# Macaron block (FFN, gated scan, FFN): new call order on four engines, a bank table for PSUM, zero matmuls placed in TensorE's gaps

## What was changed

No arithmetic is changed. (1) A table gives each product of each run or block its own PSUM bank out of all eight; the old waits for banks in the functions go, and waits for the banks' readers stand in TensorE's list instead. (2) The lists of calls of TensorE, ScalarE, VectorE and GpSimd have a new order, all through; ScalarE has one more load of a table of functions in its list. (3) The zero matmuls stand in seven groups of 48, 8, 35, 15, 48, 12 and 23 (189 in all) at other places. The core of the diff, with the lists around the start of the second FFN:

```diff
...
-        L1B, TB, ZB, AB, PG = banks[0:2], banks[2:4], banks[4:6], banks[6], banks[7]
-        def px(r):
-            return AB if r < BLOCKS else TB[0]
-        SCAN = {"z": (AB, AB, PG, PG), "ar": (AB,) + 3 * (L1B[0],), "ai": (AB,) + 3 * (L1B[1],), "k": 4 * (AB,),
-                "v": (AB, AB, TB[1], TB[1]), "g": 4 * (ZB[0],), "q": 4 * (ZB[1],), "o": 4 * (AB,)}
+        AT = {
+            "x": (4, 4, 6, 5, 0, 4),
+            "gate": (0, 3, 7, 3, 1, 3),
+            "wtr": (7, 2, 3, 7, 1, 0),
+            "shift": (1, 1, 3, 2, 4, 2),
+            "rows": (1,),
+            "l1": ((2, 5, 4, 0), (1, 3, 2, 0), (5, 0, 1, 6), (4, 3, 1, 4), (3, 1, 6, 7), (6, 7, 3, 5)),
+            "h": ((0, 6, 5, 6), (3, 7, 2, 0), (3, 0, 2, 6), (5, 4, 5, 6), (2, 3, 4, 5), (5, 0, 1, 3)),
+            "l2": ((1, 4, 3, 0), (4, 5, 3, 7), (5, 0, 6, 2), (7, 5, 2, 1), (0, 2, 1, 1), (6, 5, 1, 3)),
+            "z": (6, 1, 4, 5),
+            "ar": (2, 1, 7, 7),
+            "ai": (0, 0, 3, 4),
+            "k": (7, 6, 4, 3),
+            "v": (2, 2, 3, 5),
+            "g": (5, 7),
+            "q": (0, 2),
+            "o": (5, 4),
+        }
+        def bank_of(what, r, n=None):
+            at = AT[what][r]
+            return banks[at if n is None else at[n]]
         def scan_bank(n, b):
-            return SCAN[n][b]
+            return bank_of(n, b - FIRST_OWN if n in ("g", "q", "o") else b)
...
-        def keep_busy(pe, bank):
-            for _ in range(8):
+        def keep_busy(pe, bank, n=8):
+            for _ in range(n):
                 pe.matmul(bank[:, 0:PT], zeros[:, 0:P], zeros[:], start=True, stop=True, skip_group_check=True)
         def warm_setup(pe, i):
             if i == 0:
                 pe.wait_ge(consts, 10)
-            keep_busy(pe, ZB[1])
-        def warm_scan(pe, i):
-            if i == 0:
-                pe.wait_ge(S["relu"], 8 * BLOCKS)
-            keep_busy(pe, TB[0])
-        def warm_second(pe, i):
-            if i == 0:
-                pe.wait_ge(A["xadd"], BLOCKS - FIRST_OWN)
-            keep_busy(pe, AB)
+            keep_busy(pe, bank_of("rows", 0))
+        def warm(pe, bank, n):
+            keep_busy(pe, banks[bank], n)
...
                 pe.wait_ge(S["xT"], r + 1)
             if r == 0:
                 pe.wait_ge(w_ready[0][eh], 2 * KT)
-            if r == BLOCKS and n == 0:
-                pe.wait_ge(A["flip"], BLOCKS)
-            if r == BLOCKS and n == 1:
-                pe.wait_ge(A["ai_sq"], BLOCKS)
-            after(pe, S[("norm01", "norm23")[eh]], r * 4 + 2 * j)
-            bank, at = L1B[eh], slice(eh * BANK, (eh + 1) * BANK)
+            bank, at = bank_of("l1", r, n), slice(eh * BANK, (eh + 1) * BANK)
             for k in range(KT):
...
             mix_on_pool(pool, 2, 1)
-            mix_on_pool(pool, 3, 0)
             turn_back(pool, 0)
             norm2(pool, 1)
+            denominator(pool, 1)
+            mix_on_pool(pool, 3, 0)
             norm2(pool, 2)
-            denominator(pool, 1)
             half_turns(pool, 2)
             turn_back(pool, 1)
             turn_back(pool, 2)
+            gate_y(pool, 2)
             denominator(pool, 3)
-            gate_y(pool, 2)
             turn_forth(pool, 3)
             mix_on_pool(pool, 4, 0)
...
         def _(pe):
-            warm_setup(pe, 0)
-            warm_setup(pe, 1)
+            pe.wait_ge(consts, 10)
+            warm(pe, 0, 48)
             x_transpose(pe, 0)
-            warm_setup(pe, 2)
-            warm_setup(pe, 3)
-            warm_setup(pe, 4)
+            warm(pe, 1, 8)
+            gate_scores(pe, 0)
+            rows_transpose(pe)
             layer1(pe, 0, 0)
+            x_transpose(pe, 1)
             layer1(pe, 0, 1)
-            rows_transpose(pe)
-            x_transpose(pe, 1)
-            gate_scores(pe, 0)
+            pe.wait_ge(S["xT"], 2)
             layer1(pe, 0, 2)
-            weights_transpose(pe, 0)
             layer1(pe, 0, 3)
...
+            pe.wait_ge(S["radd"], 4)
             project_v(pe, 1)
-            project_g(pe, 2)
-            project_k(pe, 2)
+            warm(pe, 0, 35)
+            z_transpose(pe, 3)
             project_v(pe, 2)
             project_q(pe, 2)
-            z_transpose(pe, 3)
+            project_ar(pe, 3)
             project_ai(pe, 3)
-            project_ar(pe, 3)
-            warm_scan(pe, 0)
-            warm_scan(pe, 1)
+            project_g(pe, 2)
+            warm(pe, 6, 15)
+            pe.wait_ge(A["kv"], 3)
+            project_k(pe, 3)
+            project_q(pe, 3)
+            pe.wait_ge(A["flip"], 4)
+            project_g(pe, 3)
+            warm(pe, 6, 48)
+            out_product(pe, 2)
+            pe.wait_ge(A["xadd"], 1)
             project_v(pe, 3)
-            project_k(pe, 3)
-            warm_scan(pe, 2)
-            warm_scan(pe, 3)
-            warm_scan(pe, 4)
-            warm_scan(pe, 5)
-            project_g(pe, 3)
-            warm_scan(pe, 6)
-            warm_scan(pe, 7)
-            warm_scan(pe, 8)
-            project_q(pe, 3)
-            out_product(pe, 2)
-            warm_scan(pe, 9)
-            warm_scan(pe, 10)
-            warm_scan(pe, 11)
-            warm_scan(pe, 12)
-            warm_scan(pe, 13)
             x_transpose(pe, 4)
+            warm(pe, 6, 12)
             gate_scores(pe, 4)
+            pe.wait_ge(A["k"], 4)
             layer1(pe, 4, 0)
+            pe.wait_ge(S["route"], 49)
             layer1(pe, 4, 1)
-            out_product(pe, 3)
-            weights_transpose(pe, 4)
             layer1(pe, 4, 2)
+            pe.wait_ge(A["gate"], 2)
             layer1(pe, 4, 3)
-            x_transpose(pe, 5)
-            shift(pe, 4)
-            warm_second(pe, 0)
-            gate_scores(pe, 5)
+            warm(pe, 4, 23)
+            pe.wait_ge(A["qsg"], 2)
             h_transpose(pe, 4, 0)
             h_transpose(pe, 4, 1)
+            out_product(pe, 3)
+            layer2(pe, 4, 0)
+            layer2(pe, 4, 1)
+            x_transpose(pe, 5)
+            gate_scores(pe, 5)
+            weights_transpose(pe, 4)
             layer1(pe, 5, 0)
-            layer1(pe, 5, 1)
             h_transpose(pe, 4, 2)
             h_transpose(pe, 4, 3)
-            layer2(pe, 4, 0)
+            layer1(pe, 5, 1)
             layer1(pe, 5, 2)
+            layer2(pe, 4, 2)
             layer1(pe, 5, 3)
-            layer2(pe, 4, 1)
+            pe.wait_ge(S["zfree"], 19)
+            layer2(pe, 4, 3)
+            shift(pe, 4)
             weights_transpose(pe, 5)
+            pe.wait_ge(S["norm23"], 24)
             h_transpose(pe, 5, 0)
-            layer2(pe, 4, 2)
+            pe.wait_ge(S["wev"], 6)
             h_transpose(pe, 5, 1)
+            shift(pe, 5)
+            pe.wait_ge(S["zfree"], 20)
             h_transpose(pe, 5, 2)
-            layer2(pe, 4, 3)
             h_transpose(pe, 5, 3)
             layer2(pe, 5, 0)
-            shift(pe, 5)
             layer2(pe, 5, 1)
             layer2(pe, 5, 2)
             layer2(pe, 5, 3)
...
-            silu(act, 2)
             sincos(act, 2)
             squares_ar(act, 3)
-            copy_k(act, 3)
+            silu(act, 2)
             squares_ai(act, 3)
             act.preload_act_table_set("natural_log_exp_and_others")
             magnitude(act, 3)
             invert(act, 3)
+            rstd_x(act, 4)
             act.preload_act_table_set("sigmoid_and_others")
+            arctan(act, 3)
             decay(act, 3)
-            arctan(act, 3)
+            x_copy(act, 4)
+            copy_k(act, 3)
             act.preload_act_table_set("silu_and_others")
+            sincos(act, 3)
+            squares_a(act, 4, 0)
             silu(act, 3)
-            sincos(act, 3)
+            squares_a(act, 4, 1)
             act.preload_act_table_set("natural_log_exp_and_others")
-            rstd_x(act, 4)
-            x_copy(act, 4)
-            score_exp(act, 4)
-            squares_a(act, 4, 0)
-            squares_a(act, 4, 1)
             norm01(act, 4, 0)
-            rstd_x(act, 5)
             squares_a(act, 4, 2)
-            weights_copy(act, 4)
             squares_a(act, 4, 3)
...
-            save_state(dve, 0)
-            norm_t(dve, 3)
-            ratio(dve, 2)
-            ratio(dve, 1)
+            phase(dve, 2)
+            copy_im(dve, 3)
             kv_product(dve, 2)
-            phase(dve, 1)
-            phase(dve, 2)
             scans(dve, 1)
+            left(dve, 3)
+            gated_q(dve, 2)
             save_state(dve, 1)
-            copy_im(dve, 3)
-            left(dve, 3)
+            scans(dve, 2)
+            save_state(dve, 2)
             norm2(dve, 3)
-            scans(dve, 2)
-            kv_product(dve, 3)
-            gated_q(dve, 2)
-            save_state(dve, 2)
-            half_turns(dve, 3)
             turn_forth(dve, 2)
-            ratio(dve, 3)
-            phase(dve, 3)
             add_out(dve, 2)
             stats_x(dve, 4)
+            ratio(dve, 3)
```

(167 more changed lines are left out.)

352 lines of the change are left out of this document (136 added, 216 removed).

## What the kernel has to compute

```python
def _layernorm(x, g, b):
    m = jnp.mean(x, axis=-1, keepdims=True)
    v = jnp.mean(jnp.square(x - m), axis=-1, keepdims=True)
    return (x - m) * jax.lax.rsqrt(v + LN_EPS) * g + b

def _L0_ffn_ref(x, gate_W, gate_b, W1, b1, g1, be1, W2, b2, g2, be2):
    xf = x.reshape(BN, D)
    gate_scores = xf @ gate_W + gate_b                    # 4 experts
    topk_scores, topk_idx = jax.lax.top_k(gate_scores, 2)
    weights = jax.nn.softmax(topk_scores, axis=-1)
    def expert(w1, bb1, gg1, bbe1, w2, bb2, gg2, bbe2):
        h = jax.nn.relu(_layernorm(xf @ w1 + bb1, gg1, bbe1))
        return _layernorm(h @ w2 + bb2, gg2, bbe2)
    all_out = jax.vmap(expert)(W1, b1, g1, be1, W2, b2, g2, be2)
    exp_out = all_out[topk_idx, jnp.arange(BN)[:, None]]
    return (jnp.sum(weights[..., None] * exp_out, axis=1) + xf).reshape(B, N, D)

def _L0_attn_ref(x, gamma, wq, wk, wv, wa, wg, wo):
    inv_norm = jax.lax.rsqrt(jnp.sum(jnp.square(x), axis=-1, keepdims=True) + EPS)
    xn = inv_norm * x * gamma * dim ** 0.5
    q, k, v, a, g = xn @ wq, xn @ wk, xn @ wv, xn @ wa, xn @ wg
    a_real, a_imag = jnp.split(a, 2, axis=-1)
    a_complex = jax.lax.complex(a_real, a_imag)
    magnitude, phase = jax.nn.sigmoid(jnp.abs(a_complex)), jnp.angle(a_complex)
    a_complex = jax.lax.complex(magnitude * jnp.cos(phase), magnitude * jnp.sin(phase))
    _, y = jax.lax.associative_scan(                      # y[t] = a[t] * y[t-1] + k[t] * v[t]
        lambda i, j: (j[0] * i[0], j[0] * i[1] + j[1]), (a_complex, k * v), axis=1)
    return (q * jnp.real(y) * jax.nn.silu(g)) @ wo

x = x + 0.5 * _L0_ffn_ref(_layernorm(x), ...)             # x: 4 x 1024 x 256, f32
x = x + _L0_attn_ref(_layernorm(x), ...)
x = x + 0.5 * _L0_ffn_ref(_layernorm(x), ...)
```

## The kernel as it stood

| what | value |
|---|---|
| time, median of 3 (lowest to highest) | 215.55 us (213.23 to 215.67) |
| span of the profiled execution (slowest core; all cores) | 213.1 us (207.9 to 213.1) |
| TensorE busy, of it zero matmuls | 189.6 us (89%), 22.7 us in 160 matmuls |
| ScalarE, VectorE, GpSimd busy | 148.7, 135.3, 66.3 us |
| granted TensorE clock of the slowest core, mean | 0.972 |
| 0 to 30 us: TensorE busy, clock, DMA share | 24.2 us, 0.94, 0.69 |
| 30 to 110 us: TensorE busy | 78.6 of 80 us |
| 110 to 160 us: TensorE, VectorE busy | 40.8, 46.0 of 50 us |
| 160 to 175 us: TensorE busy, clock | 14.1 of 15 us, 0.77 |
| 175 to 206 us: TensorE busy | 30.5 of 31 us |

### One profiled run, no edit

The page is one execution under the profiler, slowest core; times in us unless marked ns, Lnnn a source line. Parts: engine busy times, 40 slices in busy tenths (PEclk is TensorE's granted clock), DMA queues, the critical chain, the costliest instruction groups (busy, mean ns, idle before and its releaser), DMA issues. The chain is left out here.

```text
span 213.1 us, 2992 instructions; the slowest of 8 cores (207.9 to 213.1 us)
## 1 busy us (share of the span) xinstructions
PE 189.6 (89%) x883; PEld 136.6 (64%) x893; DVE 135.3 (63%) x315; ACT 148.7 (70%) x452; POOL 66.3 (31%) x89
## 2 busy tenths in 40 slices
PE   5698989999999999999986698998669999999990
PEld 3464457656595885788865586886555546657770
DVE  1824485731473339965899889999889474133465
ACT  2485379966993987899873999646661445978851
POOL 8800000000710029387294530833305100000970
PEclk9999799999999999999999999999995899999998
DMA  5669910000000000000000000000000000000002
GB/s 158 143 161 258 292 32 3 0 0 0 0 3 2 0 3 0 0 2 2 2 0 3 0 0 0 3 0 0 2 3 0 0 0 0 2 3 0 0 29 69
DMA packets 6631, 6.25 MB, mean 29 GB/s; under 512 B 1058, under 2 KB 6488, under 8 KB 6616
## 3 DMA queue, kind: packets, MB, share of 16 engines
q1 hardware_dynamic: 6504, 6.05, 10.3%
q10 hardware_dynamic: 16, 0.01, 0.1%
q0 software_dynamic: 96, 0.01, 0.0%
HBM read 5.53 MB, written 0.52 MB: 28 GB/s over the span
## 5 line engine op out<-in xcount | busy, mean ns | idle before, releaser
L285 PE MATMUL bank<-w,xT 128*128 128x512 f32 x96 | 49.6, 642 | 1.7 <-ACT shared L516 1.3
L502 ACT ACTIVATE junk<-bank 128x256 bf16<-128x256 f32 x96 | 35.7, 380 | 18.4 <-PE bank L288 9.6
L344 PE MATMUL bank<-w,hT 128*128 128x256 f32 x192 | 45.4, 379 | 0.4 <-issue 0.3
L344 PEld LDWEIGHTS bank<-w,hT 128*128 128x128 f32 x192 | 36.5, 190 | 5.5
L550 POOL TENSOR_TENSOR shared<-shared,alpha 128x256 f32<-128x256 f32 x7 | 4.4, 631 | 103.6 <-DVE alpha L458 58.7
L285 PEld LDWEIGHTS bank<-w,xT 128*128 128x128 f32 x96 | 18.6, 204 | 18.9 <-issue 17.3
L526 ACT ACTIVATE hT<-bank,cols 128x256 f32<-128x256 f32 x48 | 24.0, 568 | 3.4 <-PE bank L323 3.3
L434 DVE TENSOR_TENSOR shared<-bank,g2b 128x512 f32<-128x512 f32 x24 | 16.3, 686 | 14.9 <-ACT junk L502 14.8
L220 PE MATMUL bank<-zeros 128*128 128x256 bf16 x160 | 22.7, 309 | 2.4 <-POOL zeros L1002 2.4
L220 PEld LDWEIGHTS bank<-zeros 128*128 128x128 bf16 x160 | 17.5, 111 | 6.9 <-POOL zeros L1002 2.4
L502 ACT ACTIVATION_READ_ACCUMULATOR junk<-bank 128x1 f32 x96 | 19.6, 204 | 0.0
(11 more groups left out here) (153 smaller groups left out, 343.8 us busy)
## 6 DMA issues: line engine op xcount, KB each, us to landing
w<-in_L_ffn_W SPq DMA_DIRECT2D x8, 256.0 KB, 4.4
x<-in_x SPq DMA_DIRECT2D x4, 256.0 KB, 6.4
g2b<-in_L_ffn_g SPq DMA_DIRECT2D x1, 512.0 KB, 7.7
out_x<-x SPq DMA_DIRECT2D x4, 128.0 KB, 1.7
w_ar<-in_L_attn_wa SPq DMA_DIRECT2D x1, 256.0 KB, 8.4
w_ai<-in_L_attn_wa SPq DMA_DIRECT2D x1, 256.0 KB, 8.5
w_k<-in_L_attn_wk SPq DMA_DIRECT2D x1, 256.0 KB, 7.7
w_v<-in_L_attn_wv SPq DMA_DIRECT2D x1, 256.0 KB, 7.6
```

The costliest lines, as they stand in the source:

```text
L285: pe.matmul(bank[:], xT[r % 2][:, tok], w1[:, k, at], start=k == 0, stop=False, skip_group_check=True)
L344: m = pe.matmul(bank[:, (e % 2) * D:(e % 2 + 1) * D], hT[r % 2][:, e, tok], w2[:, h, e * D:(e + 1) * D], start=False, stop=e % 2 == 1 and ...
L502: act.activation(junk[:, to + e, :], bank[:, e * D:(e + 1) * D], ACT.Square, accum_out=sums[:, e:e + 1]).then_inc(signal, 1)
```

## Expected

Bounds: TensorE from 30 to 110 us, VectorE with the scan's chain through ScalarE to 160, then TensorE. Gains 2.7 + 1.8 + 2.5 + 1 + 1 - 1.5 = 7.5 off 215.55 gave about 208 us, 8 in 10 between 202.5 and 213.5.

## On the chip

Change in run time: -4.1%.

The changed kernel takes 205.25 us against 215.06 us for the kernel before (medians of 4); the ratio is 0.959, with a 95% interval of 0.953 to 0.965.

What follows compares the result with a forecast made beforehand.

Steps and rivals of the forecast that it cites:

- New banks and a new order can give little from 30 to 110 us, since TensorE is full.: From 30 to 110 us: TensorE is busy 78.6 of 80 us and runs no zeros, so little can be gained.
- this 1 us: Scan work moved ahead of 110 us: may give 1 us more.
- the forth turn of block 2: Its move ahead of work of block 3 was to gain about 1.8 us.
- The second FFN starts 2.7 us sooner behind block 2's output product.: Second FFN's start: addition, statistics and rsqrt ahead of block 3's phase, sines and load bring the first transpose 2.7 us sooner.
- 1 net for banks: Layer1 of run 4: four banks end its wait for norms, about 2 us, part returning as h transposes wait; 1 summed.
- more zeros and a table load: Added table load and 29 more zeros (3.3 us, mostly in gaps): a cost of about 1.5 us.
- the delay of block 3: Counter-case: block 3's later phase, scans and output product hold up run 5; with queued zeros and new waits, 216 us.
- Zeros hold the clock and save 2.5 us.: Zeros between transpose and gate scores: a layer1 step saves 1.9 us (3.62 against 1.72), with its neighbour about 2.5.

Runs made afterwards that it cites:

- run 4: Not a follow-up kernel: the part of the kernel's own work that starts the second FFN; its first transpose came 7.8 us after block 2's output product before, 5.3 after.

## Looking back

### Why the time was near the forecast, and the reasons were mostly not

The forecast was 208 us (202.5 to 213.5), and the kernel took 205.25. It came close although most of the gain arose where it had priced little, and two of its three main steps failed. That the forecast gain of 7.5 us and the measured one of 9.8 are of one size is largely luck.

**The main cause is the order of the calls before the first FFN ends.** The new order has the scans of block 0 start at 99.5 us instead of 116.9 and three projections of block 1 done while TensorE is still full with the first FFN (71.8 of 72.3 us) and VectorE idle for 30 of 72 us. Less is then left in front of block 2: between the last layer2 step of run 3 (the end of the first FFN) and the output product of block 2, ScalarE is busy 26.6 us instead of 36.6 and VectorE 32.8 instead of 44.7. That distance falls from 48.8 to 41.2 us on the slowest core, 7.6 of the 9.6 us of span, and to 39.5 us on the five cores whose clock did not fall in it. Three kernels with a part of the new order show which part does it.

With the new order only up to that step and the old one behind it, the kernel took 207.6 and 208.5 us and the distance was 43.8 us; with the new order only for the setup, before the first transposes of h, it took 213.8 us and the distance was 48.4. With the old order up to run 3's last step and the new one behind, it took 216.6 us and the distance was 53.7. What is left of the middle's gain, 2.6 us on the slowest core and 4.3 on those whose clock stayed up, comes with the new order behind that step, and only on top of the early part. How much of it is VectorE's shorter instructions (37.1 us busy with the early part alone, 32.8 with both) and how much the order itself was not separated.

**"New banks and a new order can give little from 30 to 110 us, since TensorE is full."** This is the first step that failed. It was true of TensorE's own time there: run 3 ended 0.7 us sooner on the slowest core and 0.9 us later in the median of the cores. It was wrong about the stretch behind. A stretch filled by one engine is the place where the idle time of the others costs nothing, so it is where their later work belongs. The forecast gave this 1 us, and 1.8 us to one move within the middle (the forth turn of block 2, three VectorE products, ahead of work of block 3); the middle gave 7.6. What that one move is worth by itself was not tried.

**"The second FFN starts 2.7 us sooner behind block 2's output product."** That step happened nearly as priced: product to first transpose took 5.3 us instead of 7.8, 2.5 us less. It hardly reached the end. Putting block 2 ahead pushed block 3 back: its output product, which run 5 needs, came 20.8 us behind block 2's instead of 17.4. From block 2's product to the end the changed kernel gained 1.3 us where the forecast had 2.7, 2.5 for the clock and 1 net for banks, less up to 1.5 for more zeros and a table load (a cost that was not measured by itself). With the old order kept there and only the early part new, that stretch was just as short, 60.5 us against 60.6. The early addition is still needed in the new order: with the addition and the statistics put back behind block 3's phase, and the rest as changed, the kernel took 212.9 us. The forecast named the delay of block 3 as a danger, and then did not charge for it.

**"Zeros hold the clock and save 2.5 us."** The second step that failed is the reading of one core as all. On the slowest core before, layer1 of run 4 took 3.62 us at half clock (1.2 GHz) instead of 1.72. But in that execution only cores 2, 4 and 5 had a mean granted clock of 0.77 from 155 to 170 us; the other five had 1.00 there, and spans of 207.9 to 209.9 us beside 209.5 and 209.6 us for cores 2 and 5. From block 2's output product to the end the three took 61.9 to 62.0 us and the others 59.9 to 60.0, so the fall cost 1.9 us and not 2.5. After the change no core fell there, and three fell elsewhere: the slowest core ran eight matmuls of the projection ai of block 2 at half clock at 106 us, behind a wait of 0.9 us, for 1.7 us more than they took on a core that did not fall, and it and the two others have spans of 202.2 to 203.5 us against 199.0 to 199.5 for the rest.

```profile
106.11 3.68 PE L556 MATMUL bank<-zT,w_ai 128*128 128x256 f32 x8
109.59 1.94 PE L556 MATMUL bank<-zT,w_ar 128*128 128x256 f32 x8
```

At 188 us, in the last part of run 5, the slowest core and one other of the three ran at half clock again, for another 1.7 us. So the falls moved rather than went: 1.9 us less at one place, 1.7 us more at each of two others. What the new places of the zeros are worth by themselves was not tried.

**Banks.** The forecast gave the banks about 1 us net in run 4. Given alone, in the old order, free banks made 211.8 us out of 215.0, about 3 us, most of it before run 3's end. Whether this is a part of the changed kernel's gain was not tried, as no kernel has the new order with the old banks. On its slowest core run 3 ends only 0.7 us sooner than before, with three more projections of 1.7 us each done ahead of that point.

**The setup.** The changed kernel reaches the first transposes of h 2.5 us sooner with two layer1 steps of run 1 (3.9 us) already behind it, which looks like a gain of 6 us. It is worth about 1 us at most: with the setup of before and the new order behind it the kernel took 206.3 us instead of 205.25, and with the new setup and the old order 213.8 us, 2 us more than with free banks alone.

### What to carry to other kernels

Cut both traces at the same few instructions and compare the distances: the stretch that looks idle or slow is not always the one that pays, and a lead at an early mark can be gone 10 us later. Where one engine fills a stretch, look for what the other engines will be the bound for later and move that work into it, together with the small pieces of the full engine's work that release it; then check what chain is pushed back by whatever was put first. Read a clock fall on all cores before pricing it.

### What the runs showed of the hardware

VectorE's busy time is not a property of its instructions alone. Four mixing instructions took 4.98 us before, while GpSimd was multiplying, and 2.10 us after, when GpSimd had just ended. A pair of scans took 3.30 us beside two GpSimd products before and 1.37 us with GpSimd idle after; another pair still took 3.34 us beside such products after the change. The rows before:

```profile
109.84 4.98 DVE L468 SCALAR_TENSOR_TENSOR x<-shared,alpha,x 128x256 f32<-128x256 f32 x4
...
110.27 1.45 POOL L843 TENSOR_TENSOR kvc<-kvb,cs 128x512 f32<-128x512 f32 x1
111.80 1.33 POOL L845 TENSOR_TENSOR kvb<-kvb,sn 128x512 f32<-128x512 f32 x1
113.10 1.44 POOL L830 TENSOR_TENSOR sqa<-sqa,sqb 128x512 f32<-128x512 f32 x1
...
137.10 1.55 POOL L843 TENSOR_TENSOR kvc<-kvb,cs 128x512 f32<-128x512 f32 x1 [0.94 <-issue]
137.51 3.30 DVE L718 TENSOR_TENSOR_SCAN kvb<-mag,state,kvb 128x256 f32<-128x256 f32 x2
138.73 1.53 POOL L845 TENSOR_TENSOR kvb<-kvb,sn 128x512 f32<-128x512 f32 x1
```

and after:

```profile
109.69 0.72 POOL L538 TENSOR_TENSOR x<-x,shared 128x256 f32<-128x256 f32 x1
110.44 2.10 DVE L446 SCALAR_TENSOR_TENSOR x<-shared,alpha,x 128x256 f32<-128x256 f32 x4
...
137.31 1.37 DVE L654 TENSOR_TENSOR_SCAN kvb<-mag,state,kvb 128x256 f32<-128x256 f32 x2
```

This is part of why the same 315 VectorE instructions are busy 7.5 us less after the change; how large a part of the gain it is was not tried by itself. The Trainium skill's page "SBUF — State Buffer", section "SBUF: two separate sides", says that the pair of ports which VectorE and GpSimd share is "an exclusive lock, not a bandwidth split": whichever starts first, a GpSimd instruction or a VectorE one with two inputs in SBUF, has it for its whole instruction, and the other waits. The trace agrees in kind. The last three of the four mixing instructions took 1.30 to 1.38 us each instead of 0.48, and the two scans 1.68 us each instead of about 0.7, so each grew by 0.8 to 1.0 us, less than the 1.3 to 1.6 us of the GpSimd instruction beside it.

The falls of the clock strike some cores and not others with one and the same program (cores 1, 3 and 7 of eight at 106 us). Core 0 ran the same eight matmuls behind the same wait of 0.88 us in 2.00 us, where core 3 took 3.68. That is 1.7 us of the 4.0 us between their spans; 0.6 us was there before it. The other 1.7 us is a second fall on cores 1 and 3, from 188 us on:

```profile
187.97 1.81 PE L306 MATMUL bank<-ident,shared 128*128 128x128 f32 x8
...
190.00 2.68 PE L322 MATMUL bank<-w,hT 128*128 128x256 f32 x8
```

Core 0 took 1.09 and 1.89 us for the same two groups.
